# A mixture-of-experts kernel whose fc2 step multiplies in three rounds over the token blocks

**Profiler page.** The page is one execution under the profiler, slowest core; times in us unless marked ns, Lnnn a source line. Parts: engine busy times, 40 slices in busy tenths (PEclk is TensorE's granted clock), DMA queues, the critical chain, the costliest instruction groups (busy, mean ns, idle before and its releaser), DMA issues. The chain is left out here.

```text
span 1479.0 us, 17990 instructions
## 1 busy us (share of the span) xinstructions
PE 1393.7 (94%) x6123; PEld 1128.6 (76%) x6123; DVE 1074.4 (73%) x1632; ACT 707.3 (48%) x1072; POOL 369.2 (25%) x322
## 2 busy tenths in 40 slices
PE   7557999999999999999999999999999999999996
PEld 5335887778878788778878788778877788788885
DVE  6886768777686768867687868867786868865553
ACT  5334445444464445544554545644555545544442
POOL 1062201550034210550034310542023400420021
PEclk9659999999999999999999999999999999999999
DMA  8464555575647564575646655575646744453232
GB/s 302 191 139 107 119 105 120 172 181 112 126 116 203 117 132 104 172 181 112 125 109 199 136 114 114 172 178 114 129 102 185 151 108 79 151 137 68 50 110 81
DMA packets 452141, 200.45 MB, mean 136 GB/s; under 512 B 398816, under 2 KB 401001, under 8 KB 450130
## 3 DMA queue, kind: packets, MB, share of 16 engines
q1 hardware_dynamic: 429922, 132.27, 40.1%
q0 software_dynamic: 22128, 67.03, 14.5%
HBM read 159.50 MB, written 39.98 MB: 135 GB/s over the span
## 5 line engine op out<-in xcount | busy, mean ns | idle before, releaser
L1041 PE MATMUL ps<-w_hi,h_hi 128*128 128x512 f32 x960 | 377.5, 393 | 14.6 <-DVE w_lo L754 14.5
L1042 PE MATMUL ps<-w_lo,h_hi 128*128 128x512 f32 x960 | 374.4, 390 | 0.0
L1018 PE MATMUL ps<-yc_hi,w1c_hi 128*128 128x512 f32 x896 | 352.2, 393 | 15.6 <-DVE h L889 8.7
L1019 PE MATMUL ps<-yc_lo,w1c_hi 128*128 128x512 f32 x896 | 350.2, 391 | 0.0
L1020 PE MATMUL ps<-yc_hi,w1c_lo 128*128 128x512 f32 x896 | 350.1, 391 | 0.0
L1046 PE MATMUL ps<-w_hi,h_lo 128*128 128x512 f32 x960 | 256.6, 389 | 0.0
L1041 PEld LDWEIGHTS ps<-w_hi,h_hi 128*128 128x128 f32 x960 | 180.6, 188 | 63.8 <-DVE w_lo L754 26.8
L1018 PEld LDWEIGHTS ps<-yc_hi,w1c_hi 128*128 128x128 f32 x896 | 169.1, 189 | 57.9 <-DVE h L889 8.3
L1046 PEld LDWEIGHTS ps<-w_hi,h_lo 128*128 128x128 f32 x960 | 180.2, 188 | 37.7
L1042 PEld LDWEIGHTS ps<-w_lo,h_hi 128*128 128x128 f32 x960 | 180.5, 188 | 36.9
L1020 PEld LDWEIGHTS ps<-yc_hi,w1c_lo 128*128 128x128 f32 x896 | 169.1, 189 | 35.6
(11 more groups left out here) (162 smaller groups left out, 1520.4 us busy)
## 6 DMA issues: line engine op xcount, KB each, us to landing
w_raw<-in_L_ffn_fc_w SPq DMA_DIRECT2D x256, 256.0 KB, 2.9
w_raw<-in_L_ffn_fc_w SPq DMA_DIRECT2D x512, 64.0 KB
slots_dram<-x_blk POOLq DMA_DIRECT2D x28, 512.0 KB, 3.3
x_blk<-slots_dram SPq DMA_DIRECT2D x224, 64.0 KB
out<-x_all SPq DMA_DIRECT2D x8, 1024.0 KB, 13.1
x_all<-in_x SPq DMA_DIRECT2D x7, 1024.0 KB, 13.7
b_bc<-in_L_ffn_fc_b POOLq DMA_DIRECT2D x8, 256.0 KB, 3.8
x_all<-in_x SPq DMA_DIRECT2D x4, 256.0 KB, 3.8
```

The costliest lines, as they stand in the source:

```text
L1018: pe.matmul(bank, hi, yc_hi[:, y, q, :], start=first and q == 0, stop=False, skip_group_check=True)
L1019: pe.matmul(bank, hi, yc_lo[:, y, q, :], start=False, stop=False, skip_group_check=True)
L1041: pe.matmul(eo_s[:, b, :], h_hi[:, c, blk], w2_hi[:, w, :], start=False, stop=False, skip_group_check=True)
L1042: pe.matmul(eo_s[:, b, :], h_hi[:, c, blk], w2_lo[:, w, :], start=False, stop=False, skip_group_check=True)
```

**Starting point.**

- time, median of 3 runs: 1480.78 us (1479.81 to 1480.95)
- the profiled execution: 1480.76 us, span 1479.0 us
- TensorE multiplies, busy: 1393.7 us (94%)
- TensorE weight loads, busy: 1128.6 us (76%)
- VectorE, busy: 1074.4 us (73%)
- ScalarE, busy: 707.3 us (48%)
- GpSimd, busy: 369.2 us (25%)

**Reference program.**

```python
logits = xf @ gate_w.T
scores = jax.nn.softmax(logits, axis=-1)
topv, topi = jax.lax.top_k(scores, K)
...
de = disp.reshape(E, cap, Dm)
h = jax.nn.relu(jnp.einsum('ecd,ehd->ech', de, fc1_w) + fc1_b)
eo = jnp.einsum('ech,ehd->ecd', h, fc2_w) + fc2_b
gathered = eo.reshape(E * cap, Dm)[flat_idx]
out = jnp.sum(gathered * (gates * w)[:, :, None], axis=1)
```

**Modification.** In every fc2 step but the last of a slab, the multiplies come in three rounds over the four token blocks: `h_hi` by `w2_hi`, `h_lo` by `w2_hi`, `h_hi` by `w2_lo`. Before, the first two products of a block stood together and the `h_lo` round came last. The wait for `w2_ready` (the low part of the weights) is now ahead of the third round, and the step begins with a wait for `w2_hi_ready`. The last step of a slab keeps its order and waits for all parts at its start.

```diff
             def fc2(N):
                 s, tile, c, w = N // HT, N % HT, N % 4, N % 3
                 eo_s = ps[:, EO[s % 2]:EO[s % 2] + SB, :]
-                pe.wait_ge(w2_ready, N + 1)
                 pe.wait_ge(h_hi_ready, N + 1)
+                pe.wait_ge(w2_hi_ready, N + 1)
                 if tile == HT - 1:
                     pe.wait_ge(h_ready, N + 1)
+                    pe.wait_ge(w2_ready, N + 1)
                     for b in range(SB):
...
                     if tile == 0:
                         pe.wait_ge(eo_seeded, SB * s + b + 1)
                     pe.matmul(eo_s[:, b, :], h_hi[:, c, blk], w2_hi[:, w, :], start=False, stop=False, skip_group_check=True)
-                    pe.matmul(eo_s[:, b, :], h_hi[:, c, blk], w2_lo[:, w, :], start=False, stop=False, skip_group_check=True)
                 pe.wait_ge(h_ready, N + 1)
                 for b in range(SB):
                     blk = slice(b * P, (b + 1) * P)
-                    ins = pe.matmul(eo_s[:, b, :], h_lo[:, c, blk], w2_hi[:, w, :], start=False, stop=False, skip_group_check=True)
+                    pe.matmul(eo_s[:, b, :], h_lo[:, c, blk], w2_hi[:, w, :], start=False, stop=False, skip_group_check=True)
+                pe.wait_ge(w2_ready, N + 1)
+                for b in range(SB):
+                    blk = slice(b * P, (b + 1) * P)
+                    ins = pe.matmul(eo_s[:, b, :], h_hi[:, c, blk], w2_lo[:, w, :], start=False, stop=False, skip_group_check=True)
                 ins.then_inc(fc2_step, 1)
```

**Outcome.** The edit hardly moved the run time (-0.34%).

| | before | after |
|---|---|---|
| time, median of 7 runs each | 1480.39 us (1479.11 to 1480.95) | 1474.9 us (1473.7 to 1476.4) |
| ratio | | 0.9966, 95% interval 0.9956 to 0.9976 |
| span of the profiled execution | 1479.0 us | 1472.0 us |

The kernel is faster: the medians differ by 5.5 us, and the interval of the ratio lies clear of 1 (the two medians alone give 0.9963, inside it). The profiled pair differs by 7.0 us, more than the medians; the profiled run after, with 1473.7 us, is the fastest of its seven.

What follows compares the result with a forecast made beforehand. TensorE was taken to set the time where the change acts. Savings of 4.5 us over six experts and 2 us in the first sum to 6.5 us, giving 1474.3 us, range 1470.5 to 1478.3.

Steps and rivals of the forecast that it cites:

- TensorE is the bound, and the multiplies and their pitch stay: fc2 step: TensorE sets the time; all multiplies stay, one starting every 0.227 us, 2.72 us per step of twelve.
- More waits cost nothing, and the earlier wait for h_lo is harmless: Within an fc2 step: added waits are free, as the mid-step wait for h_lo shows 0.0 us idle.
- The way to a slower kernel: h_lo, needed 0.91 us earlier, arrives last from VectorE; about 1 us lost in seven experts, near 1487 us; slower: chance 0.03.
- Only part of the 14.5 us of waits comes back: Direct halves: steps then wait for w2_hi, begun 0.74 us before w_lo; 0.75 us saved per expert, 4.5 us over six.
- About 2 us of the first expert's 4.5 us come back: First expert's direct half: 2 us of 4.5 us won, its longest wait of 2.4 us likely having the same chain.
- The sum, 6.5 us: Whole kernel: 4.5 us over six experts plus 2 us from the first, giving 1474.3 us.

**Why the prediction was right, and where a term was off.**

The main cause of the measured outcome: in an expert's direct half (its 16 fc2 steps in a row) a late step no longer starts on the low part of the weights but on their high part, and the high part is 0.73 us earlier. With the three rounds kept and only that wait put back at the step's start, the kernel took 1480.27 us, the time of the kernel before (ratio 0.9998, 0.9989 to 1.0007). The rounds themselves bring no gain.

- *TensorE is the bound, and the multiplies and their pitch stay.* Right. The last expert's half, which has no waits, takes 43.29 us before and after.
- *More waits cost nothing, and the earlier wait for h_lo is harmless.* Right but for one place: after, the second round is booked with 0.1 us of idle in the whole kernel; it is a wait for the low part of h in the first expert, and that step takes 0.37 us more between starts, in a half that is 0.75 us shorter all the same. The way to a slower kernel, with the low part of h as the last to arrive (near 1487 us), did not come.
- *Only part of the 14.5 us of waits comes back, because w2_hi is late too; 0.75 us per expert, 4.5 us over experts two to seven.* Right. The direct halves of these six are 0.71 to 0.75 us shorter, 4.4 us in sum. One reading on the way was off, without weight in the sum: without any wait the eighth step of the second expert would start at about 438.0 (418.91 and 84 multiplies at 0.227 us) and not at about 438.7; both lie ahead of the high part. Two kernels show that the gain is the smaller of how far the wait is moved and how far the high part is ahead: moved by one multiply (0.227 us) in the old order, it gave 1.6 us over seven experts (1478.86 us); moved by four (0.91 us) with the second and third round swapped, it gave all of it (1474.77 us), as moved by eight does.
- *About 2 us of the first expert's 4.5 us come back.* This is the term that was mis-sized: 0.75 us came. Its half went from 49.45 to 48.70 us. I had taken a larger wait for a larger gain, but what is won hangs on the distance from high to low part, and that is the same there: the three waits of over 1 us that are left in its half end with the high part of the weights.
- *The sum, 6.5 us.* The direct halves gave 5.2 us, the medians 5.5 us. That the time, 1474.9 us, lies only 0.6 us from the forecast 1474.3 us is in part luck: the sum was taken from 1480.78 us, the median of three runs, and over seven runs the kernel before takes 1480.39 us.

What is left of the waits is ScalarE's order: with the high parts of tiles 6 and 7 made ahead of the next expert's tokens, the direct halves of experts one to seven became 15.1 us shorter still. But the kernel took 1479.44 us. The time came back at the start of the next expert: 16.4 us in new waits, 7.2 us in multiplies at the lower granted clock behind them. By the rows, the waits come from the next expert's weight loads, which stand in a queue behind the store of its tokens; no run has tested that.

**What to carry to other kernels.**

When a wait is moved behind other work, ask what the engine will wait for instead: the gain is the smaller of the distance moved and the lead of the next operand, so four multiplies of cover did here all that eight did. A half with longer waits won no more than the others (0.75 us each), since the distance between the two operands was the same in all. And a stage that is freed of its waits must find its next inputs loaded: read the queue that feeds the following stage before counting the gain. Here 15.1 us won in one stage were lost again in the next.

**What the runs showed of the hardware.**

- A wait costs TensorE more than the idle time that the profile books. A wait with 1.11 us of idle made its interval 1.27 us longer, since the multiply ahead is booked for 0.39 us while the pitch is 0.227 us, and the next interval was longer by another 0.11 us. The Trainium skill, page "Perfetto Trace Analysis", section "Tensor Engine Instruction (MATMUL, LD_WEIGHTS)", says of the tensor engine that the profiler computes the end of an instruction rather than observing it. The rows agree so far as the booked end (0.39 us) lies behind the start of the next multiply (0.227 us).
- The booked idle time fell by 2.8 us from before to after, while the direct halves fell by 5.2 us. A wait of about 0.17 us beyond the pitch, as in tile 11 (counted from 0) of each of the first seven direct halves before, is booked with 0.02 us of idle at most.
- A wait that binds in the middle of a step breaks the pitch there too: with the wait one multiply later in the old order, the interval behind the second stall was 0.34 us (440.04 to 440.38) instead of 0.227 us.
- A wait ahead of a multiply held its weight load too: after, the load reads only the high part of h, which was made by 437.26, and it started at 437.89, with its multiply at 437.92. All 15 waits for the high part of the weights in that trace have this distance of 0.03 us.
- TensorE's granted clock fell behind long waits: with ScalarE's order changed, it was idle for 1.82 us, worked for 1.7 us, was idle for 0.43 us, and from 472.6 to 475.0 it was granted 0.50 (1.2 GHz), where multiplies started every 0.427 us instead of every 0.227 us. In the same trace 1.56 us of idle at the start of the second expert left the clock at 1.00 (300 to 305).
